# Mixing rows fetched by indirect transfers in place of a transposed choice times a table, in a fused recurrence and expert layer

### Which function is being tuned?

```python
def attn(x, Wi, Wf, Wg, Wo, gnorm_w):          # x is layer-normed, (4, 512, 256)
    i, f, g = x @ Wi.T, x @ Wf.T, x @ Wg.T
    gate = sigmoid(f)
    v = silu(i) * (1 - gate)
    o = scan(o_t = gate_t * o_(t-1) + v_t)      # along the 512 tokens
    rms = o * rsqrt(mean(o * o) + EPS)
    return (rms * gnorm_w * g * sigmoid(g)) @ Wo.T

def ffn(x, ...):                                # 128 experts, 8 shared bases of 128 channels
    probs = softmax(x @ w_router)
    topk_p, topk_idx = top_k(probs, 4)
    topk_w = topk_p / (sum(topk_p) + EPS)
    basis = silu(x @ w_gate) * (x @ w_up)       # (T, 8, 128)
    p = amplitudes[..., 0] ** 2 + amplitudes[..., 1] ** 2
    mix = p / (sum(p, axis=-1) + EPS)           # (128 experts, 8)
    coeff = topk_w * expert_scale[topk_idx]
    out = einsum over e, k of coeff[t, e] * mix[topk_idx[t, e], k] * basis[t, k] @ w_down
    return out + silu(x @ shared_w_gate) * (x @ shared_w_up) @ shared_w_down

out = x + attn(layernorm(x), ...) + ffn(layernorm(x), ...)
```

### Which lines change?

The table `mixw` (128 experts by 8) is stored to a tensor in the chip's memory once. For each tile of 128 tokens and each of the four chosen experts, POOL issues an indirect transfer which fetches to each partition the table's row of that token's expert: 16 transfers a batch, 64 in all. DVE finds the indices with `max_index` in place of `match_replace`, and weighs and sums the fetched rows into `coef`, one tile at a time. The four transposes and the four products (with their loads) that PE made for this in each batch, and ACT's copy between them, are gone. POOL no longer makes `sumsq`, `gated_lo` and `sha_l` in the later batches; DVE makes them. In the later batches four of the first stage's products go to the banks of unit 1, so that four banks are in turn. The first batch has another order: both halves of x are loaded ahead of the weights of the forget gate, whose high part DVE makes; two negated copies of the routed weights come ahead of the search; the router comes after the forget products; the statistics of batch 1 are split and come earlier; fewer warm-up transposes.

```diff
-    WARM_UP = (18, 6, 5)
+    WARM_UP = (16, 4, 2)
+        table = nc.dram_tensor("mix_table", [NE, NK], fp32, kind="Internal").ap()
...
-        input_ps = [[gate_ps[0], gate_ps[1]]] + [[wide[1], wide[1]]] * LAST
-        outgate_ps = [[up_ps[0], up_ps[1]]] + [[wide[0], wide[0]]] * LAST
-        shgate_ps = [[wide[1], wide[0]]] + [[wide[1], wide[1]]] * LAST
-        shup_ps = [[proj, wide[1]]] + [[wide[0], wide[0]]] * LAST
+        input_ps = [[gate_ps[0], gate_ps[1]]] + [[gate_ps[1], wide[1]]] * LAST
+        outgate_ps = [[up_ps[0], up_ps[1]]] + [[up_ps[1], wide[0]]] * LAST
+        shgate_ps = [[wide[1], wide[0]]] + [[gate_ps[1], wide[1]]] * LAST
+        shup_ps = [[proj, aux]] + [[up_ps[1], wide[0]]] * LAST
...
             sp.dma_start(x_sb[0][:, 0:HT], x_v[0][:, 0:HT]).then_inc(x_half_loaded, 16)
-            sp.dma_start(rec_st[:, 0], rec_w[0]).then_inc(rec_loaded[0], 16)
             sp.dma_start(x_sb[0][:, HT:], x_v[0][:, HT:]).then_inc(x_loaded[0], 16)
-            for w in range(1, 3):
+            for w in range(3):
                 sp.dma_start(rec_st[:, w], rec_w[w]).then_inc(rec_loaded[w], 16)
...
+            sp.wait_ge(mixw_steps, 6)
+            sp.dma_start(table, mixw[:]).then_inc(table_stored, 16)
...
+            def pick(b, j):
+                pool.wait_ge(rank_ready, b * NT + j + 1)
+                for e in range(TOPK):
+                    nc.gpsimd.indirect_dma_start(picked[:, j, e], None, table,
+                                                 bass.IndirectOffsetOnAxis(rank8[:, j, e:e + 1], 0)).then_inc(picked_loaded[j], 16)
...
+            pool.wait_ge(table_stored, 16)
+            pick(0, 0)
             pool.wait_ge(downneg_ready, 1)
             nc.gpsimd.dma_start(down_lo[:], down_w, accum_op=ALU.add).then_inc(downlo_loaded, 16)
+            pick(0, 1)
+            pick(0, 2)
             for b in range(NB):
-                if b > 0:
-                    pool.wait_ge(state2_ready, b * DC + DC)
-                    nc.gpsimd.tensor_tensor(sumsq, state2[:, 0], state2[:, 1], ALU.add).then_inc(sumsq_ready, 1)
-                    for d in range(DC):
-                        pool.wait_ge(gatedhi_ready, b * DC + d + 1)
-                        low_part(gated_lo[:, d], gated[:, d], gated_hi[:, d], gatedlo_ready)
-                    for d in range(DC):
-                        pool.wait_ge(shah_ready, b * DC + d + 1)
-                        low_part(sha_l[:, d], sha[:, d], sha_h[:, d], shal_ready)
                 pool.wait_ge(meansq_ready, b + 1)
                 nc.gpsimd.tensor_tensor(rpow[:], meansq[:], neghalf[:], ALU.pow).then_inc(rpow_ready, 1)
                 wait_apart(pool, rpow_ready, b + 1)
                 nc.gpsimd.tensor_scalar(rscale[:], rpow[:], -0.5, 0.0, ALU.mult, ALU.add).then_inc(rscale_ready, 1)
                 if b < LAST:
                     normalise(b + 1)
+                    if b == 0:
+                        pick(0, 3)
+                    for j in range(NT):
+                        pick(b + 1, j)
...
+            def rank(b):
                 for j in range(NT):
-                    nc.vector.match_replace(marked[:, j], keys[:, j], logits[:, j], MARK).then_inc(marked_ready, 1)
+                    nc.vector.max_index(rank8[:, j], top8[:, j], logits[:, j]).then_inc(rank_ready, 1)
+                nc.vector.tensor_tensor(shifted[:], top8[:, :, 0:TOPK], top8[:, :, 0:1].to_broadcast([P, NT, TOPK]),
+                                        ALU.subtract).then_inc(shifted_ready, 1)
...
+            def coefs(b, j):
+                dve.wait_ge(picked_loaded[j], 16 * TOPK * (b + 1))
+                dve.wait_ge(share_ready, b + 1)
+                nc.vector.tensor_tensor(weighed[:, j], picked[:, j],
+                                        share[:, j].rearrange("p (e o) -> p e o", o=1).to_broadcast([P, TOPK, NK]),
+                                        ALU.mult).then_inc(weighed_ready, 1)
+                dve.wait_ge(weighed_ready, coefs_at(b, j + 1))
+                nc.vector.reduce_sum(coef[:, j], weighed[:, j].rearrange("p e k -> p k e"), axis=AX.X).then_inc(coef_ready, 1)
...
+            for w in range(2, 2 * NU):
+                rou_negate(w)
+            for d in range(DC):
+                decays(0, d)
             find(0)
-            mark(0)
+            rank(0)
             dve.wait_ge(small_loaded[2], 16)
+            dve.wait_ge(x_loaded[1], 16)
...
                 if b == 0:
-                    choose(0)
-                    for w in range(2, 2 * NU):
-                        rou_negate(w)
+                    shares(0)
                     recur(0, 0)
                     recur(0, 1)
                     gate(0, 0)
                     gate(0, 1)
-                    coefs(0)
+                    coefs(0, 0)
                     shared_mul(0, 0)
                     shared_mul(0, 1)
                     sum_squares(0)
+                    tile_stats(1, slice(0, HT))
                 else:
+                    for d in range(DC):
+                        decays(b, d)
                     recur(b, 0)
-                    choose(b)
                     gate(b, 0)
                     recur(b, 1)
                     gate(b, 1)
                     shared_mul(b, 0)
-                    coefs(b)
+                    shares(b)
+                    gated_low(b, 0)
+                    gated_low(b, 1)
                     shared_mul(b, 1)
+                    sum_squares(b)
+                    coefs(b, 0)
                 if 0 < b < LAST:
                     stats(b + 1)
                 mix(b, 0, 0)
+                if b == 0:
+                    tile_stats(1, slice(HT, NT))
+                    moments(1, slice(0, NT))
                 mix(b, 0, 1)
                 mean_square(b)
                 if b == 0:
                     for d in range(DC):
                         gated_low(0, d)
-                    for d in range(DC):
-                        shared_low(0, d)
-                    stats(1)
+                    mixed_low(0, 0)
+                for d in range(DC):
+                    shared_low(b, d)
+                coefs(b, 1)
                 mix(b, 1, 0)
-                mixed_low(b, 0)
+                if b > 0:
+                    mixed_low(b, 0)
...
-            def chosen_transpose(b):
-                pe.wait_ge(chosen_ready, b + 1)
-                for j in range(NT):
-                    last = nc.tensor.transpose(aux[:, j * P:(j + 1) * P], chosen[:, j], ident[:])
-                last.then_inc(chosenps_ready, 1)
-
-            def coef_sums(b):
-                pe.wait_ge(chosenT_ready, b + 1)
-                for j in range(NT):
-                    last = nc.tensor.matmul(aux[:, j * 16:j * 16 + NK + 1], chosenT[:, j * P:(j + 1) * P], mixw[:],
-                                            start=True, stop=True)
-                last.then_inc(coefps_ready, 1)
```

More of the change, by code:

```diff
@@ L94, in layer_kernel @@
         xT = sb("xT", [P, KC, T])
-        logits = sb("logits", [P, NT, LW])
-        marked = sb("marked", [P, NT, LW])
+        logits = sb("logits", [P, NT, NE])
         top8 = sb("top8", [P, NT, NQ])
-        keys = sb("keys", [P, NT, NQ])
+        rank8 = sb("rank8", [P, NT, NQ], mybir.dt.uint32)
+        shifted = sb("shifted", [P, NT, TOPK])
+        topexp = sb("topexp", [P, NT, TOPK])
+        topsum = sb("topsum", [P, NT])
+        share = sb("share", [P, NT, TOPK])
+        picked = sb("picked", [P, NT, TOPK, NK])
+        weighed = sb("weighed", [P, NT, TOPK, NK])
         negmax = sb("negmax", [P, NT])
@@ L159, in layer_kernel @@
         waited_apart = sem("waited_apart")
-        rechi_ready = sem("rechi_ready")
+        rechi_ready = [sem(f"rechi_ready{w}") for w in range(3)]
         reclo_ready = sem("reclo_ready")
@@ L179, in layer_kernel @@
         top8_ready = sem("top8_ready")
-        keys_ready = sem("keys_ready")
+        rank_ready = sem("rank_ready")
+        picked_loaded = [sem(f"picked_loaded{j}") for j in range(NT)]
+        shifted_ready = sem("shifted_ready")
+        topexp_ready = sem("topexp_ready")
+        topsum_ready = sem("topsum_ready")
+        share_ready = sem("share_ready")
+        weighed_ready = sem("weighed_ready")
         negmax_ready = sem("negmax_ready")
-        marked_ready = sem("marked_ready")
         exp_ready = sem("exp_ready")
[L184 to L187, removed]
         den_ready = sem("den_ready")
@@ L240, in moments_at, with coefs_at @@
             return h + 1 if b == 0 else 2 + b
+        def coefs_at(b, k):
+            return NT * b + k
         def rstd_at(b, k):
@@ L311, in _ @@
             nc.gpsimd.dma_start(down_hi[:], down_w).then_inc(downhi_loaded, 16)
[L312 to L316, removed]
-                rou_rest(w)
+            for w in range(2):
+                pool.wait_ge(rouneg_ready, w + 1)
+                rou_rest(w)
+            for w in range(2, 2 * NU):
+                pool.wait_ge(rouneg2_ready, w - 1)
+                rou_rest(w)
```

(105 more changed lines are left out.)

92 lines of the change are left out of this document (39 added, 53 removed).

### What did one profiled run look like?

How to read it: one execution, slowest core, us unless ns; L and a number is a source line. 1 busy time by engine, 2 the same in 40 slices (tenths; PEclk the granted TensorE clock), 3 DMA queues, 4 the chain that set the end, 5 groups by cost and what they waited for, 6 DMA issues and landing times.

```text
span 210.1 us, 3141 instructions
## 1 busy us (share of the span) xinstructions
PE 203.5 (97%) x1127; PEld 174.7 (83%) x1127; DVE 148.0 (70%) x394; ACT 90.2 (43%) x175; POOL 52.6 (25%) x57
## 2 busy tenths in 40 slices
PE   7899999989999999999999999999999999999994
PEld 7799878768898788888898788888889788888883
DVE  2686887988675948687677666687778573766764
ACT  2578891224239562215219754123326773221120
POOL 1712310590000074490000056192000029020000
PEclk9999999999999999999999999999999999999999
DMA  4999976000000020000001030000001000000001
GB/s 124 385 409 218 166 113 114 3 18 7 27 28 25 16 86 3 0 0 25 28 0 50 0 100 5 0 2 25 18 10 48 2 0 3 3 0 25 3 25 50
DMA packets 7041, 11.36 MB, mean 54 GB/s; under 512 B 1009, under 2 KB 5233, under 8 KB 7025
## 3 DMA queue, kind: packets, MB, share of 16 engines
q0 software_dynamic: 1440, 5.51, 11.3%
q1 hardware_dynamic: 5008, 5.51, 7.7%
q10 hardware_dynamic: 576, 0.14, 0.3%
HBM read 9.05 MB, written 2.10 MB: 53 GB/s over the span
## 4 chain that ended last, share of the span: by engine, by line
PE 81%; DVE 8%; DMA 7%; issue 1%; ACT 1%; SPq 0%; POOL 0%; DVEq 0%
PE wide L747 20%; PE gate_ps L825 20%; PE up_ps L825 19%; PE proj L754 9%; DMA rou_lo<-routed_w 4%; DMA x_sb<-x 3%; PE wide L770 3%; PE up_ps L754 2%; DVE mixed L613 2%; PE wide L762 1%; PE aux L840 1%; PE aux L848 1%; PE gate_ps L754 1%; DVE basis L598 1%; DVE bn L492 1%
## 5 line engine op out<-in xcount | busy, mean ns | idle before, releaser
L409 ACT ACTIVATE act<-gate_ps 128x512 f32<-128x512 f32 x32 | 19.1, 598 | 77.6 <-PE gate_ps L825 77.6
L613 DVE SCALAR_TENSOR_TENSOR mixed<-basis,coef,mixed 128x128 f32<-128x128 f32 x112 | 40.4, 361 | 4.0
L598 DVE TENSOR_TENSOR basis<-act,up_ps 128x512 f32<-128x512 f32 x32 | 22.0, 687 | 25.5 <-ACT act L409 25.5
L825 PE MATMUL gate_ps<-rou_hi,xT_hi 128*128 128x512 f32 x64 | 26.7, 417 | 0.2 <-DMA rou_lo<-routed_w 0.2
L825 PE MATMUL gate_ps<-rou_hi,xT_lo 128*128 128x512 f32 x64 | 25.3, 396 | 0.0
L825 PE MATMUL up_ps<-rou_hi,xT_hi 128*128 128x512 f32 x64 | 25.3, 395 | 0.0
L825 PE MATMUL up_ps<-rou_hi,xT_lo 128*128 128x512 f32 x64 | 25.3, 395 | 0.0
L825 PE MATMUL up_ps<-rou_lo,xT_hi 128*128 128x512 f32 x64 | 25.2, 394 | 0.0
L825 PE MATMUL gate_ps<-rou_lo,xT_hi 128*128 128x512 f32 x64 | 25.1, 393 | 0.0
L323 POOL TENSOR_TENSOR state<-state 128x512 f32<-128x512 f32 x3 | 3.8, 1272 | 85.1 <-ACT state L387 85.1
L747 PE MATMUL wide<-xT_hi,rec_hi 128*128 128x512 f32 (+1 forms) x40 | 15.6, 390 | 0.0
(11 more groups left out here) (189 smaller groups left out, 461.3 us busy)
## 6 DMA issues: line engine op xcount, KB each, us to landing
rou_hi<-routed_w POOLq DMA_DIRECT2D x4, 512.0 KB, 8.4
rou_lo<-routed_w POOLq DMA_DIRECT2D x4, 512.0 KB, 7.0
out<-out_sb SPq DMA_DIRECT2D x16, 128.0 KB, 1.7
x_sb<-x SPq DMA_DIRECT2D x3, 512.0 KB, 3.5
rec_st<-rec_w SPq DMA_DIRECT2D x3, 256.0 KB, 6.6
down_hi<-down_w POOLq DMA_DIRECT2D x1, 640.0 KB, 8.6
down_lo<-down_w POOLq DMA_DIRECT2D x1, 640.0 KB, 6.2
x_sb<-x SPq DMA_DIRECT2D x2, 256.0 KB, 4.6
```

Of the source, the lines that this page charges most:

```text
L409: nc.scalar.activation(act[u][:], gate_ps[u][:], ACT.Silu).then_inc(act_ready[u], 1)
L598: nc.vector.tensor_tensor(basis[u][:], act[u][:], up_ps[u][:], ALU.mult).then_inc(basis_ready[u], 1)
L613: nc.vector.scalar_tensor_tensor(m[:], basis[u][:, k * P:(k + 1) * P], c, m[:], ALU.mult, ALU.add).then_inc(mix_steps, 1)
L825: last = nc.tensor.matmul(ps[:], part[:, k, s], r[:, w, k], start=(k == 0 and n == 0 and r is rou_hi), stop=(k == KC - 1 and n == 1 and r ...
```

### What were the times without the change?

| | |
|---|---|
| time, median of 3 | 211.11 us (210.96 to 211.45) |
| profiled execution's own time | 211.86 us |
| its span | 210.1 us |
| PE busy | 203.5 us (97%) |
| DVE busy | 148.0 us (70%) |
| ACT busy | 90.2 us (43%) |
| POOL busy | 52.6 us (25%) |
| PE in the chain that ended last | 81% |

### What was predicted before the run?

PE was taken to set the time, busy for 203.5 of 210.1 us. From 211.1 us, less 4.9 (PE work) and 1.0 (mixedT_lo wait), plus 0.3, the forecast was 205.5 us, range 202.8 to 210.0.

### Faster or slower?

The kernel now needs 1.1% less time.

The changed kernel takes 208.69 us (median of 4, 208.23 to 209.80) and the kernel before, beside it, 211.08 us: a ratio of 0.989 (95% interval 0.986 to 0.992), 2.4 us faster. The forecast was 205.5 us, 5.6 us faster. The profiled execution took 209.80 us with a span of 208.0 us, the slowest of the four; the spans of the others are 206.4, 206.8 and 207.0 us.

A forecast was written before the change was run, and what follows sets the result against it.

The forecast's parts named there:

- The later batches: Later batches: the chain of waits is PE alone, so work taken off PE comes off the end, 1.23 us in batch 1.
- 1.23 us "for four batches": PE, all four batches: transposes (0.44 us) and table products (0.79 us) removed, together 1.23 us in batch 1, 4.9 us for four.
- 1.0 us for the DVE wait: First batch's second stage: PE's 1.4 us wait for mixedT_lo should mostly go, counted as 1.0 us saved.
- 1.23 + 1.0 - 0.3: First batch: 1.23 us of PE work and 1.0 us of wait saved; the sum's 0.3 us is added time.
- The indirect transfers: POOL, each batch: 16 indirect issues at an assumed 1.0 us, 16 us in all, ending near 81, ahead of rpow at 86.80.
- the limit at 1.35 us: POOL's queue in batch 1: the issues have some 21.5 us before rpow, 1.35 us each.
- The slower outcome: POOL's queue: at 1.8 us an issue, xn of two batches comes 7.2 us late, kernel about 220 us; slower: 0.18.
- DVE in the later batches: DVE takes over sums and low parts, 3 to 4 us more per later batch, with few tenths of PE waits expected.

### Why the prediction had the direction right and the size too large

The main cause of the outcome: in the three later batches PE alone sets the pace, so the transposes and small products taken off it (0.44 and 0.79 us a batch) come off the end, 48.78 to 47.55 us a batch, 3.7 us in all. The first batch is not PE's. Up to the mean square of its states it is a chain from ACT to DVE, which the new order starts later and makes longer, and it takes back about 1.3 us. The sum is the 2.4 us measured.

**The later batches: right.** The step was that each later batch is PE alone and gives 1.23 us, the time of the transposes and products taken out. With dummy work of the same shapes put back on PE in these three batches the kernel took 212.22 us in place of 208.69 us, and a batch 48.87 us in place of 47.55 us. The rotated banks and the freed ACT and POOL brought nothing of their own; whether the gain needs the rotated banks was not tried.

**The step that failed: 1.23 us "for four batches".** The prediction carried a rate read in batch 1, the second of the four batches, into the first one, where the chain is another. PE did reach the first unit 2.3 us earlier there (25.04 in place of 27.35 us), but it then waited 1.4 us for the routed weights and 2.0 us for DVE's mean square. At full clock PE was busy for 58.07 us of the changed first batch, in place of 59.38 us, and idle for 5.4 us, in place of 3.8 us. What came off PE became idle time of PE.

**The second miss: 1.0 us for the DVE wait.** The prediction took PE's 1.4 us wait for the low part of the first mixed tile (mixedT_lo) as work of DVE that could move out of the way. That wait did go, but its 1.0 us did not come off the end. The statistics of batch 1 only changed places on a DVE that is busy nearly without a break from the first silu on; now they stood ahead of the mean square. With their second half put back behind it the kernel took 207.66 us, 1.0 us less, and PE's wait for the mean square fell from 2.0 to 0.6 us.

**What the prediction did not see: the order on ACT.** In the first batch the change also moves ACT's negation of the down weights ahead of the exponents and of the first silu, though their load lands only at 19.55 us. ACT stood 2.2 us, copied for 1.3 us, and the first silu came at 23.80 in place of 21.32 us, the mean square at 38.49 in place of 36.00 us. The same move made in the old kernel cost 2.2 us (213.13 against 210.95 us). Moved back in the changed kernel it gained nothing in the median by itself (208.71 us): the silu came at 22.12 us, but DVE then stood 1.2 us for the fetched rows, and the mean square came only 0.4 us earlier. With this wait taken out as well, by moving the coefficients of the first tile behind the sums of squares on DVE, the mean square came at 36.93 us and the kernel took 207.56 us. Two waits stood one behind the other. The negation is not all of the lateness: at 22.12 us the silu is still 0.8 us later than 21.32 us, as the largest logits, which the exponents need, come later from DVE in the new order (18.85 in place of 18.10 us); no run moved that back.

**The account.** The later three batches take 146.93 us before and 143.25 us after. Both profiled executions took 1.8 us more than their spans. The medians less these 1.8 us and the later batches leave 211.08 - 1.8 - 146.93 = 62.4 us for the first batch before, and 208.69 - 1.8 - 143.25 = 63.6 us after: 1.3 us more with the roundings, where 1.9 us less were forecast (1.23 + 1.0 - 0.3). This is the whole miss of 3.2 us. The traces agree. The profiled execution of the old kernel started 0.67 us late (a load of x), which takes its first batch from 63.17 to 62.5 us. With that taken off, PE took up the transposes of the first mixed tile 2.3 us later after the change (38.73 against 36.4 us); behind them the 1.4 us wait for mixedT_lo was gone, and in three traces at full clock a new wait of 0.3 us for the next normed input had come: 2.3 - 1.4 + 0.3 = 1.2 us.

**The indirect transfers: nearer to the edge than forecast.** The prediction put an issue of an indirect transfer on POOL at about 1.0 us, an assumption that no row showed, and the limit at 1.35 us. POOL is busy for 0.94 us at least, and 0.30 us lie between two, so one comes every 1.25 us or more, and the 16 of batch 1 took 20.5 us where 16 us were forecast. In batch 1 they ended 0.5 us ahead of the mean square; in batches 2 and 3 the power of the mean square started without any idle time behind the last of them. The slower outcome, with the next batch's normed input (xn) late, did not come, but there is hardly a margin: in batch 1 xn ended at 95.02 us and its transposes started at 95.67 us, in batch 2 it ended at 143.21 and they started at 143.23 us. The Trainium skill, in "DMA: Bandwidth & Descriptors", section "Anatomy of one DMA — SWDGE (gpsimd) path", puts the fixed time of a transfer issued by POOL at about 2.0 us; the trace agrees with a median of 2.2 us from issue to landing. In the first batch, where the large loads of the weights run beside them, some took longer: with the down weights negated late one took 4.98 us, and with PE's work put back in the later batches, which leaves the first batch as it was, one took 7.5 us. Without the 16 fetches of the first batch, which leaves its expert part out, the kernel took 208.18 us, 0.5 us less and inside the spread; at full clock its two executions (207.53 and 207.73 us) are about 1 us below the changed kernel's three, so a share of the fetches in the first batch's loss stays open.

**DVE in the later batches: right.** Forecast were 3 to 4 us more a batch and hardly a wait; measured are 3.7 and 4.1 us more, and no wait of PE.

What stays open: the runs do not split the 1.3 us exactly (with PE's work put back in the later batches, 1.0 us of the loss falls to the first batch). The two waits taken out gave back 1.1 us, the statistics put back 1.0 us, and these were not tried together; the later router and search, and the fetches, were not priced. The granted clock has no part in the 1.3 us, since the two middle executions of the changed kernel (208.61 and 208.78 us) ran at full clock.

### What carries over to other kernels?

A saving on the busiest engine counts only in the stages in which that engine has no idle time: price it stage by stage, and follow the chain of the first stage, where loads and other engines lead, on its own. An in-order engine that waits for a load holds everything behind it, so ahead of a chain put only what is already there. When a wait is taken away and the time stays, look for the next wait on the same engine before giving the theory up; here two stood in series, and only both together gave 1.1 us.

### What did the runs show of the hardware that was not expected?

PE's granted clock can fall to its lower level (1.2 of 2.4 GHz) behind a gap of 2 us. In the profiled execution of the changed kernel PE was idle for 1.99 us ahead of 38.73 us, and the clock stood at 0.75, 0.50 and 0.90 in the three stretches of 2 us from 38 us on:

```profile
38.00:40.00 2.00, 1.27 (x4) 1.10 (x5) 1.96 (x7) 0.28 (x1) 1.26 (x1) 0.75 0.01 1
40.00:42.00 2.00, 2.00 (x6) 1.52 (x6) 1.97 (x6) 0.00 (x0) 1.78 (x3) 0.50 0.04 8
42.00:44.00 2.00, 2.00 (x13) 1.73 (x12) 1.86 (x6) 0.60 (x1) 1.78 (x3) 0.90 0.00 0
```

Matmuls of 512 columns then followed one another at 0.43 us in place of 0.23 us. Such a fall does not come each time: the run with PE's work put back had the same 2.0 us wait at a clock of 1.00, and its three other executions stood at 1.00 too. Nor does it come at a fixed distance: with the down weights negated late the wait of 2.05 us ended at 38.30 us, the clock stood at 0.95, 0.50 and 0.69 in the same three stretches, and the matmuls slowed down only from 39.7 us on.

What a fall costs can be read twice. The execution of the changed kernel with it took 209.80 us, the other three, at a clock of 1.0, 208.23 to 208.78 us. And the first product of batch 1 comes 26.3 us behind the mean square in the two traces with a fall, and 25.2 us behind it in three at full clock (PE's work put back, no fetches, both waits out): 1.0 us.

How far the length of the gap decides is not shown. Where the statistics came late and the wait was 0.6 us, all five executions kept 0.999 or more; with both waits out the profiled execution had waits of 1.1 us and a clock of 1.0, but two of the other four stood at 0.988 and 0.99. Of the sixteen executions of the kernel before beside the experiments two stood at 0.997 and the others at 0.999 or more. So idle time of PE can have a second price beside its own length, in some of the executions.
